# Directed graph layers: steps reordered, work moved from VectorE to GpSimd and ScalarE, first step run matrix by matrix

## What was changed

- Step 0 runs matrix by matrix over the four graphs, with `proj_nth` as its count; its first matrix is split chunk by chunk, two low parts on GpSimd (`split_first_low`), one on VectorE. The loads of the states go ahead of the weights, and the first bias is loaded in three parts.
- The second directed layer ends as the others do: ScalarE norms (`d_norm`), GpSimd multiplies by gamma and adds beta. `centre` and VectorE's `d_scale_and_shift` are gone; `minus_r` and the shift are made in all steps.
- The scores of the first pair wait for one convolution of the step before, not for all. The two pairs of scores are apart. The transposes of the next states come ahead of the last graph's second and third projection, and VectorE takes those states two projections earlier.
- Low and high parts of the later weights are made in another order (`LOWS`), and the side masks in step 3, not 1.

```diff
+LOWS = [(0, 1), (2,), (0,), (1, 2), (0, 1), (2,)]
+def proj_nth(t, g, m):
+    return m * GROUP + g if t == 0 else (t * GROUP + g) * MATS + m
...
-            for pair in range(PAIRS):
-                for g in (2 * pair, 2 * pair + 1):
-                    sp.dma_start(features[:, g:g + 1, :], graphs_of(x, g, 1)).then_inc(x_in[g], 16)
-                load_weights(0, range(1) if pair == 0 else range(1, MATS))
-            sp.dma_start(d_bias[:, 0, :, :], directed_bias[0].partition_broadcast(P)).then_inc(first_bias_in, 16)
+            for g in range(GROUP):
+                sp.dma_start(features[:, g:g + 1, :], graphs_of(x, g, 1)).then_inc(x_in[g], 16)
+            for c in range(CHUNKS):
+                sp.dma_start(raw[:, first_chunk(c)], weights[:, first_chunk(c)]).then_inc(first_raw_in[c], 16)
+            load_first_bias(0)
+            for m in range(1, MATS):
+                load_weights(0, (m,))
+                load_first_bias(m)
...
             def high_scores(t, pair):
                 if t:
-                    pe.wait_ge(conv_ready, nth(t - 1, GROUP - 1))
+                    pe.wait_ge(conv_ready, nth(t - 1, 3 * pair))
...
+            def first_projections():
+                transpose_h(0, 0)
+                transpose_h(0, 1)
+                project(0, 0, matrices=(0,))
+                transpose_h(0, 2)
+                transpose_h(0, 3)
+                project(0, 1, matrices=(0,))
+                project(0, 2, matrices=(0,))
+                high_scores(0, 0)
+                project(0, 3, matrices=(0,))
+                high_scores(0, 1)
+                project(0, 0, matrices=(1,))
+                project(0, 1, matrices=(1,))
+                add_cross(0)
+                project(0, 2, matrices=(1,))
+                project(0, 3, matrices=(1,))
+                project(0, 0, matrices=(2,))
+                transpose_d_delta(0)
+                project(0, 1, matrices=(2,))
+                transpose_h(1, 0)
+                transpose_h(1, 1)
+                project(0, 2, matrices=(2,))
+                project(0, 3, matrices=(2,))
...
-                project(t, 1, matrices=(0,))
-                high_scores(t, 0)
-                high_scores(t, 1)
-                project(t, 1, matrices=(1, 2))
-                add_cross(t)
-                project(t, 2)
-                transpose_d_delta(t)
-                project(t, 3)
-                transpose_h(t + 1, 0)
-                transpose_h(t + 1, 1)
+                    project(t, 1, matrices=(0,))
+                    high_scores(t, 0)
+                    project(t, 1, matrices=(1,))
+                    high_scores(t, 1)
+                    project(t, 1, matrices=(2,))
+                    add_cross(t)
+                    project(t, 2)
+                    transpose_d_delta(t)
+                    project(t, 3, matrices=(0,))
+                    transpose_h(t + 1, 0)
+                    transpose_h(t + 1, 1)
+                    project(t, 3, matrices=(1, 2))
...
-            def centre(t, g):
-                at = h[:, t % HALVES, g, :]
-                dve.scalar_tensor_tensor(at, at, mv[:, g, 0:1], d_gamma[:, t // HALVES, :], ALU.subtract, ALU.mult)\
-                   .then_inc(centred, 1)
-
-            def d_scale_and_shift(t, g):
-
-                at = h[:, t % HALVES, g, :]
-                dve.wait_ge(d_rstd_done, nth(t, g))
-                dve.wait_ge(centred, nth(t - HALVES, g))
-                dve.scalar_tensor_tensor(at, at, rstd[:, g:g + 1], d_beta[:, t // HALVES, :], ALU.mult, ALU.add)\
-                   .then_inc(h_ready[t % HALVES], 1)
...
+                    take_projection(t, 3, matrices=(0,))
+                    if has_residual(t - 1):
+                        residual(t - 1, 3)
+                    if opens:
+                        pre_norm_stats(t + 1, 1)
+                    take_hT_low(t + 1, 0)
+                    take_hT_low(t + 1, 1)
+                    take_projection(t, 3, matrices=(1,))
+                    for m in lows if t % HALVES else lows[:1]:
+                        split_low(t // HALVES + 1, m)
+                    find_scales(t)
+                    take_projection(t, 3, matrices=(2,))
...
+            def split_first_low(c):
+                at = first_chunk(c)
+                pool.wait_ge(first_high_done, c + 1)
+                pool.tensor_tensor(w_parts[0][1][:, at], raw[:, at], w_parts[0][0][:, at].bitcast(F32), ALU.subtract)\
+                    .then_inc(first_low_done, 1)
```

More of the change, by code:

```diff
@@ L187, in build @@
         x_in = [sem(f"x_in_{g}") for g in range(GROUP)]
-        x_later_in, adj_in, adjT_in, first_bias_in, first_params_in, params_in = (
-            sem("x_later_in"), sem("adj_in"), sem("adjT_in"), sem("first_bias_in"), sem("first_params_in"), sem("params_in"))
+        x_later_in, adj_in, adjT_in, first_params_in, params_in = (
+            sem("x_later_in"), sem("adj_in"), sem("adjT_in"), sem("first_params_in"), sem("params_in"))
+        later_bias_in = sem("later_bias_in")
+        first_bias_in = [sem(f"first_bias_in_{m}") for m in range(MATS)]
         raw_in = [sem(f"raw_in_{m}") for m in range(MATS)]
+        first_raw_in = [sem(f"first_raw_in_{c}") for c in range(CHUNKS)]
+        first_high_done, first_low_done = sem("first_high_done"), sem("first_low_done")
         out_stored = sem("out_stored")
-        FIRST_PARAMS, LATER_PARAMS = 16 * 2, 16 * 7
+        FIRST_PARAMS, LATER_PARAMS = 16 * 2, 16 * 6
         built, high_done, split_done, side_mask_ready = sem("built"), sem("high_done"), sem("split_done"), sem("side_mask_ready")
@@ L242, in w_of, with first_chunk @@
             return [part[:, :].rearrange("p (m c e) -> p m c e", m=MATS, c=CHUNKS) for part in w_parts[t // HALVES % 2]]
+        def first_chunk(c):
+            return slice(c * FEATS, (c + 1) * FEATS)
         def graph(t, g):
@@ L329, in wait_weights, with wait_first_chunk @@
                     pe.wait_ge(split_done, t // HALVES * MATS + m + 1)
+            def wait_first_chunk(c):
+                if c < CHUNKS - 1:
+                    pe.wait_ge(first_low_done, c + 1)
+                else:
+                    pe.wait_ge(split_done, 1)
             def project(t, g, matrices=range(MATS)):
@@ L335, in project @@
                 for m in matrices:
-                    if t or g:
-                        pe.wait_ge(proj_ready, (t * GROUP + g - 1) * MATS + m + 1)
-                    if g == 0:
+                    n = proj_nth(t, g, m)
+                    if n >= MATS:
+                        pe.wait_ge(proj_ready, n - MATS + 1)
+                    if g == 0 and n:
                         wait_weights(t, m)
                     for c in range(CHUNKS):
-                        last = product(pe, w_bank[m][:, 0:FEATS], hT_of(t, c, g), [part[:, m, c, :] for part in w_of(t)],
+                        if n == 0:
+                            wait_first_chunk(c)
+                        last = product(pe, w_bank[n % MATS][:, 0:FEATS], hT_of(t, c, g), [part[:, m, c, :] for part in w_of(t)],
                                        start=(c == 0), stop=(c == CHUNKS - 1))
@@ L620, in take_high @@
                     at = slice(m * LAYER // MATS, (m + 1) * LAYER // MATS)
-                    act.wait_ge(raw_in[m], 16 * (layer + 1))
+                    act.wait_ge(raw_in[m], 16 * (layer + (m > 0)))
                     act.activation(w_parts[layer % 2][0][:, at], raw[:, at], ACT.Copy).then_inc(high_done, 1)
@@ L663, in directed @@
                     pre_norm(t + 1, (0, 1))
-                take_high(t // HALVES + 1, range(2) if t % HALVES == 0 else range(2, MATS))
+                take_high(t // HALVES + 1, LOWS[t] if t % HALVES else LOWS[t][:1])
                 take_hT_high(t + 1, 0)
@@ L668, in directed @@
                     pre_norm(t + 1, (2, 3))
+                if t % HALVES == 0:
+                    take_high(t // HALVES + 1, LOWS[t][1:])
                 if kind(t + 1) == "D":
-                    if has_residual(t):
-                        d_norm(t, 0)
-                        d_norm(t, 1)
+                    d_norm(t, 0)
+                    d_norm(t, 1)
                     take_hT_high(t + 1, 2)
                     take_hT_high(t + 1, 3)
-                    if has_residual(t):
-                        d_norm(t, 2)
+                    d_norm(t, 2)
                 else:
@@ L785, in attention, with take_first_high @@
                         take(*item)
-            take_high(0, (0,))
+            def take_first_high(c):
+                at = first_chunk(c)
+                act.wait_ge(first_raw_in[c], 16)
+                act.activation(w_parts[0][0][:, at], raw[:, at], ACT.Copy)\
+                   .then_inc(first_high_done if c < CHUNKS - 1 else high_done, 1)
+            take_first_high(0)
+            take_first_high(1)
             take_hT_high(0, 0)
-            take_high(0, (1,))
+            take_first_high(2)
             take_hT_high(0, 1)
-            take_high(0, (2,))
```

(114 more changed lines are left out.)

53 lines of the change are left out of this document (22 added, 31 removed).

## The computation

```python
u = jnp.einsum('bid,bjd->bij', h, h) / temper
a = jax.nn.softmax(u, axis=-1)
delta = a * adjacency_matrix
attn = delta / (jnp.sum(delta, axis=-1, keepdims=True) + 1e-10)
hl, hs, hr = h @ wl.T + b_l, h @ ws.T + b_s, h @ wr.T + b_r
ctx = (jnp.einsum('bij,bjd->bid', attn * upper, hl) + diag_a[..., None] * hs
       + jnp.einsum('bij,bjd->bid', attn * lower, hr))
o = (ctx - mean) / jnp.sqrt(var + LN_EPS) * g + beta
h = jax.nn.relu(o)
# after the first and after the third directed layer: x = x + h, and h is normed anew from x
```

## The kernel as it stood

| what | before |
|---|---|
| median of 3 runs | 407.31 us (407.1 to 448.56) |
| the profiled execution: its time, its span | 409.12 us, 406.8 us |
| TensorE matmul busy | 383.2 us (94%), 2264 matmuls |
| VectorE, ScalarE, GpSimd busy | 312.1 us (77%), 162.3 us (40%), 96.9 us (24%) |
| GpSimd `h<-h,directed_gamma` and `h<-h,directed_beta` | 16 of each, mean 1101 ns |
| VectorE L909 and L917, second directed layer | 8 of each, median 608 and 610 ns |
| VectorE low parts of one matrix, L930 | 18, mean 1393 ns |
| ScalarE high parts of one matrix, L622 | 18, mean 1157 ns |
| DMA of the first 10 us, of 10 to 20 us | 210 GB/s, 274 GB/s |

### Profiler output for the unedited kernel

How to read it: one execution, slowest core, us unless ns; L and a number is a source line. 1 busy time by engine, 2 the same in 40 slices (tenths; PEclk the granted TensorE clock), 3 DMA queues, 4 the chain that set the end, 5 groups by cost and what they waited for, 6 DMA issues and landing times.

```text
span 406.8 us, 6563 instructions; the slowest of 8 cores (401.2 to 406.8 us)
## 1 busy us (share of the span) xinstructions
PE 383.2 (94%) x2264; PEld 337.3 (83%) x2264; DVE 312.1 (77%) x1020; ACT 162.3 (40%) x367; POOL 96.9 (24%) x161
## 2 busy tenths in 40 slices
PE   5799999998979999999899999999999989999995
PEld 4699888896779889899589688798896878889885
DVE  2758989888977888899858699797797964558672
ACT  2225333334212024134454523344225376667570
POOL 2101581693220220671661000000101180000000
PEclk9599999999989999999999999999999999999995
DMA  7999611000110101111000004000000000000101
GB/s 213 271 282 214 121 51 42 19 0 8 56 56 3 56 0 27 38 53 32 28 0 2 1 2 137 39 0 2 0 2 0 0 2 2 19 22 22 39 21 39
DMA packets 9039, 19.54 MB, mean 48 GB/s; under 512 B 1584, under 2 KB 5808, under 8 KB 8880
## 3 DMA queue, kind: packets, MB, share of 16 engines
q1 hardware_dynamic: 9008, 19.14, 16.5%
HBM read 17.57 MB, written 1.57 MB: 47 GB/s over the span
## 4 chain that ended last, share of the span: by engine, by line
PE 64%; DVE 20%; POOL 5%; ACT 4%; issue 3%; DMA 3%; SPq 1%; DVEq 0%; POOLq 0%
PE bank L109 16%; PE bank L110 15%; PE bank L111 15%; PE bank L565 5%; PE bank L550 4%; PE bank L537 3%; DMA raw_weights<-in_weights 3%; DVE weights_low L930 2%; DVE proj L845 2%; DVE hT L830 2%; DVE stats L899 2%; DVE h L893 2%; DVE features L838 2%; PE bank L324 1%; PE bank L352 1%
## 5 line engine op out<-in xcount | busy, mean ns | idle before, releaser
L109 PE MATMUL bank<-weights_high,hT 128*128 128x384 f32 x288 | 101.8, 353 | 7.6 <-DVE hT L830 5.0
L111 PE MATMUL bank<-weights_high,hT 128*128 128x384 f32 x288 | 98.3, 341 | 0.0
L110 PE MATMUL bank<-weights_low,hT 128*128 128x384 f32 x288 | 98.2, 341 | 0.0
L109 PEld LDWEIGHTS bank<-weights_high,hT 128*128 128x128 f32 x288 | 55.6, 193 | 11.1 <-DVE hT L830 6.8
L110 PEld LDWEIGHTS bank<-weights_low,hT 128*128 128x128 f32 x288 | 55.6, 193 | 0.5
L111 PEld LDWEIGHTS bank<-weights_high,hT 128*128 128x128 f32 x288 | 55.3, 192 | 0.0
L845 DVE TENSOR_TENSOR proj<-bank,directed_bias 128x384 f32<-128x384 f32 x72 | 39.4, 553 | 16.9 <-PE bank L111 16.8
L633 ACT ACTIVATE hT<-bank 128x384 fp32r<-128x384 f32 x48 | 21.4, 490 | 57.2 <-PE bank L324 57.1
L109 PE MATMUL bank<-hT,weights_high 128*128 128x512 f32 x108 | 42.8, 397 | 0.7 <-DVE hT L830 0.6
L110 PE MATMUL bank<-hT,weights_high 128*128 128x512 f32 x108 | 42.1, 390 | 0.0
L111 PE MATMUL bank<-hT,weights_low 128*128 128x512 f32 x108 | 42.1, 389 | 0.0
(11 more groups left out here) (122 smaller groups left out, 748.7 us busy)
## 6 DMA issues: line engine op xcount, KB each, us to landing
raw_weights<-in_weights SPq DMA_DIRECT2D x18, 576.0 KB, 4.0
out<-features SPq DMA_DIRECT2D x8, 192.0 KB, 1.9
directed_bias<-in_directed_bias SPq DMA_DIRECT2D x1, 1152.0 KB, 16.2
features<-in_x SPq DMA_DIRECT2D x4, 192.0 KB, 5.2
features<-in_x SPq DMA_DIRECT2D x1, 768.0 KB, 13.7
directed_bias<-in_directed_bias SPq DMA_DIRECT2D x1, 576.0 KB, 12.8
directed_gamma<-in_directed_gamma SPq DMA_DIRECT2D x1, 576.0 KB, 15.5
directed_beta<-in_directed_beta SPq DMA_DIRECT2D x1, 576.0 KB, 12.8
```

The costliest lines, as they stand in the source:

```text
L109: pe.matmul(out, left[0], right[0], start=start, stop=False)
L110: pe.matmul(out, left[0], right[1], start=False, stop=False)
L111: return pe.matmul(out, left[1], right[0], start=False, stop=stop)
```

## Expected

The prediction took TensorE, busy 94% of the span, as the bound. It summed 2.5 us from the opening and 4 us from the directed steps to 6.5 us, forecasting 400.8 us, range 396.5 to 405.5 us.

## Measured

Faster: a run takes 3.2% less time than it did.

The kernel after takes 394.31 us (median of 4 runs, 394.06 to 394.67), the kernel before, timed beside it, 407.31 us (median of 3 runs, 407.1 to 407.76). The ratio is 0.968 with a 95% interval of 0.9661 to 0.9699: 13 us less, faster by over 2%. A fourth time of before, 448.56 us, was disturbed and is in no comparison.

The account below looks back on a forecast made before the run.

Parts of the forecast that it names:

- the relief of VectorE: Second directed layer: 16 VectorE operations of 0.61 us taken away, part of the 4 us expected back in the directed steps.
- What bounds the kernel: Whole kernel: TensorE, busy 94% of the span, so only its idle time and low-clock time can be won.
- the sum for the directed steps: Directed steps: TensorE's waits ended by VectorE, 3.5, 2.0, 1.2 and 0.9 us; 4 of these 7.6 us expected back.
- the wait of 1.2 us before the bilinear layers: End of the directed layers: TensorE's wait for the states of ScalarE, 1.2 us of the 7.6 us listed.
- The opening, 2.5 us: Start of the kernel: earlier first product, no pause for the second matrix and an earlier clock rise, 2.5 us in all.
- an earlier first product: Opening: first matrix lands near 10.6 us, first product starts near 11.2 us instead of 11.86 us, 0.6 us won.
- the pause before the second matrix: Opening, at 16.1 us: four graphs on one matrix cover TensorE's wait of 1.02 us, 1.0 us won.
- 1 us for the clock: Opening: with no pause the clock may rise two microseconds or so earlier, worth about 1 us.
- The reason for the directed gain: Directed steps: 16 operations off VectorE, transposed states fed earlier and first scores waiting for less bring 4 us.
- The wait of 2.0 us for the masked scores: Directed steps: a wait of TensorE counted as ended by VectorE, 2.0 us of the 7.6 us listed.
- The other side, priced at 410 us: GpSimd's longer chain and later side masks delay a step's scales, or a pause drops the clock; slower by over 2%: 0.04.

## Afterwards

### Why the prediction was too cautious

**The main cause of the outcome.** The directed steps lost nearly everything by which they stood above TensorE's own time. The steps took 29.25, 30.60, 32.55, 29.27 and 28.88 us (medians of the cores, from the first transpose of the masked scores in one step to that in the next) and take 28.04, 28.05, 28.05, 28.05 and 28.41 us: 10.0 us. The opening adds 2.3 us on the mean core. Runs with single parts show who paid. Parting the two pairs of scores, with the shorter wait, shortened the five steps by 4.8 us on the mean core, moving the side masks and the shift by 2.3 us, both together by 6.3 us; the whole kernel took 3.7, 3.6 and 5.8 us less. The step-0 reordering alone brought 4.4 us. The rest of the 13 us, about 3 us as a difference of runs, comes from the early transposes and the relief of VectorE together. Each of the two costs 2.2 us when it alone is taken back, so their shares overlap and cannot be added. No single part carries the result. The new order of the weights' high and low parts was in no run by itself.

**What bounds the kernel, right.** The prediction had TensorE as the bound, with idle time and the low clock as all that can be won. In the kernel after TensorE is busy for 96% of the span.

**The step that failed: the sum for the directed steps.** It listed 7.6 us of waits there and credited 4 us, without a run or a row for the share, and it put nothing for the low clock in these steps. 10.0 us came back, for three reasons.

The waits nearly all went. Between step 0 and step 5 the idle time of TensorE, in pauses over 0.15 us, was 6.5 us on the mean core and is under 0.1 us; only the wait of 1.2 us before the bilinear layers, behind these steps, stayed (1.5 us now). The list of waits was also short by a row of the kernel before:

```profile
PE bank L109 <- DVE hT L830: 0.9, 2, 0.7
```

A wait cost more than its idle time. Step 1 had 0.75 us of idle time and was 1.21 us longer than now, step 4 0.95 and 1.22 us, step 2 2.03 and 2.55 us. A part of this is how idle time is counted: from the end of one matmul's record to the start of the next, while records of matmuls in a row overlap. The pause of 0.74 us in step 1 is 1.02 us from start to start, where the matmuls around it start 0.14 us apart, so it cost 0.88 us. The rest is not explained.

The low clock added to it. Step 3 had 1.7 to 2.9 us of idle time and was 4.5 us longer. Before, the granted clock fell once on each of the eight cores after a pause in step 2 or 3; after, no core fell between 25 and 205 us. Core 2 of the kernel before, behind its pauses (PE, PEld, DVE, ACT, POOL busy, PEclk, DMA share, GB/s):

```profile
116.00:120.00 4.00, 3.84 (x16) 3.87 (x17) 2.00 (x5) 0.66 (x2) 0.19 (x1) 0.59 0.00 0
```

With only the side masks and the shift moved, step 3 took 32.5 us on the four cores where the clock fell and 30.95 us on the four where it did not, so one fall there cost 1.55 us.

The lengths of the steps before were there to be read before the change. Their shortest, 28.88 us, was the better bound for the gain: 150.6 us less five times that is 6.2 us, and the true floor of 28.05 us gives 10.3 us.

**The opening, 2.5 us: right in the mean by luck, too low for the slowest core.** The sum was 0.6 us for an earlier first product, 1.0 us for the pause before the second matrix and 1 us for the clock. The first product came 1.6 us earlier on the mean core (1.75 us on core 2), not 0.6: the whole first matrix was estimated to land near 10.6 us, and ScalarE split its last chunk from 9.37 us on. The pause before the second matrix was read from core 2, where it was 1.02 us; five cores had none, and on the mean core it was 0.2 us. TensorE's clock rose about 4 us earlier on core 2, at 16.2 instead of 20.4 us, and not two, but the mean core only spends 1.2 us less at the low clock, worth about 0.5 us by my estimate, as a matmul of 384 columns starts every 0.32 us there and every 0.175 us at the high clock. The misses cancel: 2.3 us on the mean core. On core 2, the slowest of both profiled executions, the opening gave 3.6 us. Made alone it shortened the kernel by 4.4 us; 0.8 us of this lay in the steps behind it.

**The reason for the directed gain, half wrong.** The prediction put the relief of VectorE by 16 operations first. With the scores parted and all 16 operations still on VectorE, steps 4 and 5 already stood at 28.04 us. With the 16 operations put back on VectorE in the kernel after, step 3, which carries half of them, took 28.11 us, against 28.05 us; only steps 4 and 5 grew, by 1.6 and 0.5 us, as two of the operations took 4.79 instead of 1.13 us beside GpSimd's side masks. The wait of 2.0 us for the masked scores, put down to VectorE's work, was VectorE standing idle in program order behind GpSimd. Feeding the states early and shortening the wait of the scores, also in the prediction, were real causes.

**The other side, priced at 410 us, did not come.** It feared that GpSimd's longer chain and the later side masks hold up the scales, or that a new pause drops the clock. GpSimd is busy for 14.7 us more. Its gamma and beta now run beside the masking of step 4; TensorE waits 0.16 us there by the profile, and the stretch to step 5 is 28.41 us, 0.36 us over the floor. No pause in the directed steps dropped the clock.

### What to carry to other kernels

Where a loop's steps repeat the same work, compare their lengths in the trace: what the long ones have over the shortest can be won. Here it was more than the sum of the idle times (10.0 against 6.5 us), because each pause cost some tenths over its idle time and one of two microseconds could cost the clock. Read a wait on all cores before it goes into a sum: one of 1.02 us on the slowest core was 0.2 us on the mean core. Look in an in-order queue for small operations that wait for a slow engine, and move them behind the work that the bounding engine needs. When an engine's work is moved in time, ask which operations of its neighbour it now runs beside.

### What the runs showed of the hardware

A VectorE operation can wait for a whole GpSimd operation and not merely slow down. With the end of the second directed layer put back on VectorE in the kernel after, two operations took 4.79 us instead of 1.13 us beside side masks of 2.40 and 2.71 us, and each ended 0.4 us after the mask beside it. In the kernel before the `pre_var` of 128x2 took 2.11 us beside a side mask, where its median is 0.17 us. VectorE's projection with its bias, which reads one operand from a bank, took its usual 0.55 us beside the same masks. The kernel after has it too, in step 4, where the masking of the scores (a median of 0.29 us) meets GpSimd's gamma and beta:

```profile
140.50 1.16 POOL L1317 TENSOR_TENSOR h<-h,directed_beta 128x384 f32<-128x384 f32 x1
140.50 0.28 DVE L930 CUSTOM_DVE_ANT_0 e<-e,adj_t 128x128 f32<-128x128 f32 x1
140.81 1.00 DVE L930 CUSTOM_DVE_ANT_0 e<-e,adj_t 128x128 f32<-128x128 f32 x1
141.62 1.06 POOL L1315 TENSOR_TENSOR h<-h,directed_gamma 128x384 f32<-128x384 f32 x1
141.74 1.09 DVE L930 CUSTOM_DVE_ANT_0 e<-e,adj_t 128x128 f32<-128x128 f32 x1
142.89 0.33 PE L402 MATMUL bank<-ident,e 128*128 128x128 f32 x1 [0.16 <-DVE delta_sum L930]
```

Each of the two slow operations ends 0.15 us after the GpSimd operation beside it. The Trainium skill, in "SBUF — State Buffer", section "Who interferes with whom", says that VectorE and GpSimd share one pair of ports, that a VectorE instruction with two SBUF inputs contends with a GpSimd instruction that reads SBUF, and that in a two-port mode whoever comes first keeps the pair for the whole instruction while the other fully blocks. The traces agree for two inputs: the scaling and the masking have them and ended only after GpSimd's operation. `pre_var`, a `tensor_scalar` with one such input, fits the second kind, as it ended 0.03 us after the mask; whether it ran in a two-port mode no trace here shows.

Pauses of two microseconds can cost the clock, and which core pays is not fixed. In the kernel before six cores fell after the single pause of 2.0 us in step 2; cores 2 and 7 kept a clock of 1.00 there and fell in step 3, after pauses of 0.94 and 1.28 us with a microsecond of matmuls between them. With only the opening changed all eight fell after that same pause. With only the masks and the shift moved, only the second place was left, and four cores of eight fell at it. With the scores and the masks both moved the pauses in steps 1 to 3 were under a microsecond, and no core fell there. The pause before the last transposes ahead of the bilinear layers shows the same: at 1.2 us no core of the kernel before fell and at 1.5 us none of the kernel after, at 2.0 us five of eight fell with the scores alone parted, at 2.1 us two of eight with the masks moved too. In the opening of the kernel after, TensorE stood still for 2.4 to 3.0 us before the first product on every core; seven cores worked at the low clock behind it, and core 5, with a pause of 2.9 us, did not. The Trainium skill, in "TensorE: Matmul & The Clock Gate", section "What's actually happening", describes the same two levels, 1.2 GHz as the state of rest and 2.4 GHz after sustained work; the levels of 0.50 and 1.00 in these traces agree.
